# Flamingo block on one core: key rows in slots of 32, values made in strips, gate weights made once

**Trace summary.** One profiled execution on the slowest core, in us unless ns is written; L12 is line 12 of the kernel. 1 busy time (PEld: TensorE's weight loads), 2 busy tenths in 40 slices (PEclk: granted clock), 3 DMA queues, 4 the chain that ended last, 5 costly groups with the idle time before them and its releaser, 6 DMA issues.

```text
span 565.2 us, 15846 instructions
## 1 busy us (share of the span) xinstructions
PE 450.5 (80%) x4773; PEld 350.8 (62%) x4774; DVE 351.7 (62%) x1360; ACT 217.6 (39%) x622; POOL 245.0 (43%) x375
## 2 busy tenths in 40 slices
PE   7898888998697899999569878787766799999300
PEld 4665555665576699999236555454546699999200
DVE  4677876656458366666426786777545565666493
ACT  4444443223141244444042443333323466666121
POOL 5432654344355054555210234554346144445356
PEclk9799987567655899999965997778875899999755
DMA  7690000000000122222200001000010122222241
GB/s 212 223 323 17 21 21 15 7 20 21 20 21 26 23 67 66 68 67 58 69 19 21 20 21 30 29 21 21 20 58 25 38 62 67 65 64 63 72 118 56
DMA packets 38668, 31.91 MB, mean 56 GB/s; under 512 B 6984, under 2 KB 32245, under 8 KB 38613
## 3 DMA queue, kind: packets, MB, share of 16 engines
q1 hardware_dynamic: 34069, 21.81, 13.7%
q0 software_dynamic: 4544, 9.38, 5.0%
HBM read 20.22 MB, written 10.95 MB: 55 GB/s over the span
## 4 chain that ended last, share of the span: by engine, by line
PE 58%; DVE 18%; issue 7%; ACT 4%; POOL 3%; DMA 3%; another core or an unknown queue 2%; PEld 2%; SPq 1%; PEldq 1%; POOLq 1%; ACTq 0%; DVEq 0%
PE bank L698 54%; PE bank L701 4%; DVE room L1327 3%; DVE mx L1304 3%; ACT room L1093 2%; PEld bank L698 2%; DVE x L1289 1%; DMA o_rows<-room,ids 1%; DVE room L1337 1%; POOL wa L675 1%; PEldq L343 1%; DMA gate<-in_L_ffn_gate_w 1%; POOL xg_rows L586 1%; SPq L427 1%
## 5 line engine op out<-in xcount | busy, mean ns | idle before, releaser
L626 POOL DMA_INDIRECT o_rows<-room,ids x78 | 78.2, 1003 | 101.2 <-issue 44.8
L698 PE MATMUL bank<-room 128*128 128x128 f32 x624 | 85.2, 280 | 2.5 <-issue 2.2
L698 PE MATMUL bank<-wa,room 128*128 x624 | 82.8, 276 | 1.2 <-ACT room L1154 1.1
L586 POOL DMA_INDIRECT xg_rows<-xfa,slots x64 | 64.5, 1008 | 41.2 <-DVE cum L1398 22.7
L698 PEld LDWEIGHTS bank<-room 128*128 128x128 f32 x624 | 77.2, 195 | 5.4 <-ACT room L1159 2.6
L698 PEld LDWEIGHTS bank<-wa,room 128*128 128x128 f32 x624 | 76.2, 192 | 1.6 <-issue 1.5
L1029 ACT ACTIVATE room<-bank 128x128 f32<-128x128 f32 (+1 forms) x110 | 31.2, 283 | 96.6 <-PE bank L701 94.2
L1304 DVE TENSOR_REDUCE mx<-bank 128x4 f32<-128x324 f32 x128 | 54.4, 487 | 21.0 <-PE bank L698 21.0
L1093 ACT ACTIVATE room<-bank 108x384 f32<-108x384 f32 x128 | 52.3, 493 | 29.1 <-PE bank L698 28.4
L1464 DVE COPY room<-wa 128x512 f32 x78 | 33.4, 428 | 40.2 <-issue 32.0
L1159 ACT ACTIVATE room<-bank,b_cols 128x128 f32<-128x128 f32 x156 | 44.6, 369 | 27.9 <-PE bank L698 20.8
(11 more groups left out here) (190 smaller groups left out, 746.9 us busy)
## 6 DMA issues: line engine op xcount, KB each, us to landing
room<-xg_rows SPq DMA_DIRECT2D x78, 65.0 KB
wa<-in_L_ffn_w SPq DMA_DIRECT2D x1, 2048.0 KB, 9.8
wb<-in_L_ffn_W SPq DMA_DIRECT2D x1, 2048.0 KB, 15.8
ob<-o_rows SPq DMA_DIRECT2D x32, 64.0 KB, 2.0
wb<-o_rows SPq DMA_DIRECT2D x6, 256.0 KB, 4.3
o_rows<-room,ids POOLq DMA_INDIRECT x78
x<-in_x SPq DMA_DIRECT2D x4, 256.0 KB, 4.5
xg_rows<-xfa,slots POOLq DMA_INDIRECT x64
```

The costliest lines, as they stand in the source:

```text
L586: pool.indirect_dma_start(out=xg_dram, in_=xfa[:, at, :], in_offset=None, out_offset=bass.IndirectOffsetOnAxis(ap=slots[:, at, k:k + 1], a ...
L626: pool.indirect_dma_start(out=o_dram[l], in_=o_sb[t.slot(UN)][:, :], in_offset=None, out_offset=bass.IndirectOffsetOnAxis(ap=ids[t.slot(UN ...
L698: return pe.matmul(out_, lhsT, rhs, start=start, stop=stop)
```

**Starting point.**

| | before |
|---|---|
| time, median of 3 | 572.78 us (570.7 to 576.19) |
| profiled execution, its time | 566.92 us |
| its span | 565.2 us |
| TensorE matmul busy | 450.5 us (80%) |
| TensorE weight load busy | 350.8 us (62%) |
| VectorE busy | 351.7 us (62%) |
| ScalarE busy | 217.6 us (39%) |
| GpSimd busy | 245.0 us (43%) |
| mean granted clock of TensorE | 0.812 |

**Reference program.**

```python
# xattn, per layer: 16 heads of 8 features; the context is the same in both layers
Q = ln(x) @ Wq;  K = ctx @ Wk;  V = ctx @ Wv            # layer 1 adds biases
attn = softmax(einsum('bqhd,bkhd->bhqk', Q, K) * SCALE)
x = x + tanh(g_xattn[l]) * (einsum('bhqk,bkhd->bqhd', attn, V) @ Wo)
# ffn, per layer: the two best of 8 experts per token
logits = ln(x) @ gate
w = softmax over the two largest logits
x = x + tanh(g_ffn[l]) * sum over the two of w * (act(xn @ W1[e]) @ W2[e])
# layer 0: gelu; layer 1: relu, biases, and a layer norm with gamma and beta around the sum
```

**Modification.** The slots become 32 rows wide (27 used, the rest zero), so that a window fills 128 partitions and a slot is one 32-partition strip. Values are no longer spread before the product: for each window and slot one product of 32 context rows with 32 columns of Wv writes one strip, and VectorE's masked copy repeats the result for the four heads. The copies on GpSimd (`cx`) are gone. Four batches of values are made early, and one per step after them. The gate weights (exponential, sum, reciprocal) are made once per layer, behind the steps. The running counts move from VectorE to GpSimd. The expert number is written straight into the row. The statistics of one sequence are taken in every step instead of two in every other step.

```diff
 KS = 25
-M = G * KC
-V_EARLY = ((), ((0, 1), (1, 2), (2, 3), (3, 0)), ((4, 6), (5, 7)), ((6, 7),), ((7, 7),))
-VE = sum(len(v) for v in V_EARLY)
+SL = 32
+M = G * SL
+W = NC * G * KC
+VE = 4
...
                 part_ = keep[:, lo:hi, :].rearrange("p c (j d) -> p c j d", j=G)
-                fill(part_, [[0, hi - lo], [-KC, G], [0, HD]], -first, 1, ALU.is_ge, 0.0)
-                fill(part_, [[0, hi - lo], [KC, G], [0, HD]], KC - 1, -1, ALU.is_ge, 0.0)
+                fill(part_, [[0, hi - lo], [-SL, G], [0, HD]], -first, 1, ALU.is_ge, 0.0)
+                fill(part_, [[0, hi - lo], [SL, G], [0, HD]], KC - 1, -1, ALU.is_ge, 0.0)
+            link(pool.tensor_copy(keep_v[:, :, :, :], keep[:, :, :].unsqueeze(2).to_broadcast([M, NC, G, G * HD])))
+            link(pool.memset(kz[:, :, :, :].rearrange("p b c (j k) -> p (b c j) k", j=G)[:, :, KC:SL], 0.0))
...
                         eps_, r_, q_, nq = (rstd[:, k, :] for k in range(4))
+                        two = mv[:, s.slot(UN):s.slot(UN) + 2, :]
...
                         S["xn"].wait(pool, s.back(1))
-                        rsqrt(rs, of, r_, eps_, mv[:, :, 1], mhalf[:, 0:2])
+                        rsqrt(rs, of, r_, eps_, two[:, :, 1], mhalf[:, 0:2])
                         rs.wait(pool, of, 2)
-                        pool.tensor_tensor(q_, mv[:, :, 0], r_, ALU.mult).then_inc(rs.sem, 1)
+                        pool.tensor_tensor(q_, two[:, :, 0], r_, ALU.mult).then_inc(rs.sem, 1)
...
                         pool.tensor_scalar(nq, q_, -1.0, None, ALU.mult).then_inc(rs.sem, 1)
+                    if live_pair(b6):
+                        cu = S["cu"]
+                        S["rk"].wait(pool, b6)
+                        pool.tensor_tensor(cum[:, :], cum[:, :], mb[:, 0, :], ALU.add).then_inc(cu.sem, 1)
+                        cu.wait(pool, b6, 1)
+                        pool.tensor_tensor(cum[:, :], cum[:, :], mb[:, 1, :], ALU.add).then_inc(cu.sem, 1)
...
                     if live_pair(ready) and (ready.c == B - 1) == (ready is b6):
-                        S["f4"].wait(pool, ready, 4)
+                        S["f4"].wait(pool, ready)
...
-            def spread(n):
-                if 4 <= n < VE + 4:
-                    pool.wait_ge(v_made, n - 3)
-                elif VE + 4 <= n < B + 4:
-                    pool.wait_ge(c_made, NC * (n - 3 - VE))
-                elif n >= B + 4:
-                    pool.wait_ge(v_made, VE + n - 3 - B)
-                src = ctxT[:, n % B * KL:(n % B + 1) * KL]
-                pool.tensor_copy(cx[n % UN][:, :, :].rearrange("p c (j k) -> p c j k", j=G), windows(src, 1, G))\
-                    .then_inc(cx_made, 1)
-            SPREADS = {0: (0, 1, 2, 3), 1: (4, 5), 2: (6, 7), 3: (8, 9), 4: (10, 11), 8: (12,), 9: (13,), 11: (14,), 12: (15,),
-                       B + 1: (B, B + 1), B + 2: (B + 2, B + 3), B + 3: (B + 4, B + 5), B + 4: (B + 6, B + 7)}
...
                 if s == 0:
-                    hear(pool, "ones")
-                    for g in range(3):
-                        hear(pool, f"ctxS{g}")
-                for n in SPREADS.get(s, ()):
-                    spread(n)
-                if s == 2:
...
                 steps(attention(l), more if l == 0 else lambda s: None)
-                if l == 0:
-                    for b in range(8, B):
-                        spread(B + b)
...
-            def v_chunk(l, b, c, o):
-                return mm(o[0:M, :], cx[b % UN][:, c, :], wv[l][:, :])
...
-                pe.wait_ge(cx_made, B * l + b + 1)
+                cols = wv[l][:, :].rearrange("p (g j d) -> p g j d", g=G, j=G)
                 for c in range(NC):
-                    ins = v_chunk(l, b, c, o[:, c * D:(c + 1) * D])
+                    rows32 = ctxT[:, b * KL + c * KS:b * KL + c * KS + SL]
+                    for j in range(G):
+                        ins = mm(o[SL * j:SL * (j + 1), c * G * HD:(c + 1) * G * HD], rows32, cols[:, :, j, :])
...
                         unread(bank[2][:, :], 4)
-                    waits = {3: "kzd0_0", 2: "woS", 4: "kza0_1", 5: "kzd0_2"}
-                    for b, o in V_EARLY[s] if s < len(V_EARLY) else ():
-                        if b in waits:
-                            hear(pe, waits[b])
-                        if b > 5:
-                            pe.wait_ge(v_kept, b)
-                        vals(0, b, bank[o])
+                    if s == 1:
+                        for b in range(VE):
+                            vals(0, b, bank[2][:, b * NC * G * HD:])
...
                         rows32 = slice(32 * g, 32 * g + 32)
-                        mm(bank[g][:, 0:NC * M], q_s[b.slot(2)][rows32, :],
-                           kz[rows32, b.c, :, :]).then_inc(S["sc"].sem, 1)
+                        mm(bank[g][:, 0:W], q_s[b.slot(2)][rows32, :],
+                           kz[rows32, b.c, :, :].rearrange("p c (j k) -> p (c j) k", j=G)[:, :, 0:KC]).then_inc(S["sc"].sem, 1)
...
                     if l == 0:
-                        pe.wait_ge(v_kept, max(min(b.c + 1, VE), 5))
-                        if b.c >= VE:
-                            pe.wait_ge(c_kept, NC * (b.c - VE + 1))
+                        pe.wait_ge(v_kept, b.c + 1)
                     elif b.c == 0:
-                        pe.wait_ge(v_kept, VE + B)
+                        pe.wait_ge(v_kept, 2 * B)
...
-                def more_values(s, k):
-                    for vb, vc, o in late_chunks(s.c)[k:k + 1]:
-                        pe.wait_ge(v_kept, VE)
-                        pe.wait_ge(cx_made, vb + 1)
-                        v_chunk(0, vb, vc, o).then_inc(c_made, 1)
+                def more_values(s):
+                    if late_batch(s.c) is not None:
+                        if late_batch(s.c) == VE:
+                            hear(pe, "kzd0_2")
+                        pe.wait_ge(v_kept, late_batch(s.c))
+                        vals(0, late_batch(s.c), bank[7][:, 288:])
...
                 steps(attention(l), more(l))
-                S["f4"].wait(pe, Step(B - 1), 6)
+                S["cu"].wait(pe, Step(B - 1))
+                S["f4"].wait(pe, Step(B - 1), 1)
...
                     layers[0]["x2"].wait(pe, Step(B - 1))
-                    free = {9: VE + 7, 10: VE + 8, 15: VE + 9}
-                    names = {11: "kza1_0", 12: "kza1_1", 14: "gate1S"}
-                    for b, o in ((8, 5), (9, 3), (10, 4), (11, 0), (12, 1), (13, 6), (14, 2), (15, 5)):
-                        if b in free:
-                            pe.wait_ge(v_kept, free[b])
-                        if b in names:
-                            hear(pe, names[b])
-                        vals(1, b, bank[o])
+                    for b in range(8, B):
+                        vals(1, b, bank[5 if b < 13 else 6][:, (b - 8) % 5 * NC * G * HD:])
...
                 if l == 0:
-                    pe.wait_ge(v_kept, VE + 11)
+                    pe.wait_ge(v_kept, B + 8)
...
                 def step(s):
-                    b1, b2, b3, b4, b6 = (s.back(n) for n in (1, 2, 3, 4, 6))
-                    if live_pair(b6):
-                        S["f3"].wait(act, b6, 9)
-                        act.activation(gexp[:, :], gap[:, :], ACT.Exp).then_inc(S["ew"].sem, 1)
+                    b1, b2, b3, b4 = (s.back(n) for n in (1, 2, 3, 4))
...
                 steps(attention(l), more(l))
+                layers[l]["f3"].wait(act, Step(B - 1))
+                say(act.activation(gexp[:, :], gap[:, :], ACT.Exp), f"gexp{l}")
...
-                dve.tensor_tensor(v_s[:, b, :, :].rearrange("p c (g e) -> p c g e", g=G),
-                                  src[0:M, 0:NC * D].rearrange("p (c g e) -> p c g e", c=NC, g=G),
-                                  keep[:, :, :].unsqueeze(2).to_broadcast([M, NC, G, G * HD]), ALU.mult)\
+                dve.tensor_tensor(v_s[:, b, :, :].rearrange("p c (g j d) -> p (c g) j d", g=G, j=G),
+                                  src[:, 0:NC * G * HD].rearrange("p (q d) -> p q d", d=HD).unsqueeze(2)
+                                  .to_broadcast([M, NC * G, G, HD]),
+                                  keep_v[:, :, :, :].rearrange("p c g (j d) -> p (c g) j d", j=G), ALU.mult)\
...
                 link(dve.memset(ctxT[C:C + 1, :], 1.0))
+                link(dve.memset(ctxT[0:C, B * KL:B * KL + SL], 0.0))
...
                         dve.wait_ge(ld[f"x{n.c // 4}"], 16)
-                    S["rs1"].wait(dve, Step((n.c | 1) - 2))
-                    norm_stats(S["ln1"], n, x[:, seq(n)], stats[n.slot(2)][:, :], mv[:, n.slot(2), :], 0)
+                    S["rs1"].wait(dve, Step((n.c | 1) - UN))
+                    norm_stats(S["ln1"], n, x[:, seq(n)], stats[n.slot(2)][:, :], mv[:, n.slot(UN), :], 0)
...
                         dve.reciprocal(den[:, :], bank[6][:, T:2 * T]).then_inc(rc.sem, 1)
-                    for vb, vc, o in late_chunks(s.c) if l == 0 else ():
-                        dve.wait_ge(c_made, NC * (vb - VE) + vc + 1)
```

(118 more changed lines are left out.)

**Outcome.** Slower: a run takes 0.77% more time than it did.

The changed kernel takes 573.38 us (median of 42 runs, 569.1 to 576.41) where the kernel before takes 572.88 us (42 runs, 563.48 to 582.59). The ratio is 1.0077 with a 95% interval of 1.006 to 1.0094; it leaves out executions more than 1.5% above the fastest of the same kernel, which are 25 of the 42 of the kernel before and none of the changed one, while the medians of all lie 0.1% apart. The change makes the kernel no faster, and by that ratio at most 0.8% slower. The traced executions lie further apart than that (spans of 565.2 us before and 574.9 us after): the one before was among the short ones of its kernel, the one after the longest of its own. So of the 9.7 us between the two traces the runs bear out at most some 4 us.

The account below looks back on a forecast made before the run. TensorE was taken to set the pace of attention and the hand-over to the experts. Gains of 1, 3, 5, 7, 3 and 2 us, together 21 us, gave 551 us, range 536 to 566 us.

Parts of the forecast that it names:

- The value products: Value products of both layers on TensorE: a batch, 1.3 us before, would take 0.4 to 1.2 us with 32 moving columns.
- The hand-over to the experts: Between layer 0's attention and the experts: without GpSimd's copy, TensorE's eight value batches run under the scatters, gaining 7 us.
- The drain of layer 0: End of layer 0's attention: eight value batches lie among dependent work at a clock of 0.55; gain 5 us.
- Statistics once a step fill a wait for TensorE: Attention steps: statistics taken once a step fill a wait for TensorE; gain 2 us.
- GpSimd's sums and pads: Sums and pads on GpSimd, priced at nothing because they have slack.
- Four batches leave the start: Start of the kernel: four value batches leave it, gaining 3 us of 5, as loads run beside them.
- VectorE's six operations fewer: VectorE loses six operations a pair, 16 us in all; 3 us counted as gain, the rest lying under TensorE.
- a trade of value products: Twelve late attention steps: each trades two thirds of an old batch for a whole new one; 0 to 4 us, say 1.
- The rival that was named: Layer 1's attention: TensorE's clock falls from 0.80 to 0.55, adding 37 us, kernel 589 us; any slower end had chance 0.06.

**Why the prediction was wrong.**

The prediction was 551 us, with 536 to 566 us as the range; the kernel took 573.4 us, where the kernel before took 572.9 us.

The main cause: the change moves GpSimd's indirect DMAs (four scatters per pair of sequences, 4.9 us together) onto the stretch of the attention step in which TensorE has its groups of many small products, and under them TensorE takes, by the stamps, mostly four to six small products each 0.74 us. One such group is the 24 products with `keep` that make the softmax denominators; it takes 0.9 us by itself, and under the scatters it is through only when they are, up to 4.9 us after its stamped start. VectorE, which takes the reciprocal of the denominators, waits with it, and ScalarE behind that. With the scatters held back until the step's scores are through, and nothing else altered, the changed kernel took 552.6 us, 21 us less. With layer 1's scatters taken out of its steps, those steps took 104.0 us in place of 128.7 us. The move of the statistics is enough to bring the scatters forward: that part alone, put into the kernel before, made it 592.8 us, 19 us longer. It is not the only part that does so: with the statistics alone put back, the changed kernel took 569.6 us, only 4 us less, and which other part is at work was not separated.

Step by step:

- The value products, forecast at 0.4 to 1.2 us a batch from the 48 ns of products beside each other: right. They cost 0.60 us a batch, 19.1 us of TensorE in place of 41.1 us.
- The hand-over to the experts: "The copy goes, so the batches run under the scatters: 7 us". The size came, by another way. From the end of layer 0's last scatter to the experts' first product it took 8.1 us in place of 15.2 us. But under the scatters the value products came at four or five each 0.74 us, and 124 of the 192 ran behind the last scatter, in 1.94 us: they are short, and wait for no copy. (The forecast read 175.75 us as the end of the copies; that was the first of eight, and the last ended at 181.83 us.)
- The drain of layer 0, where eight batches lie among dependent work: 5 us forecast. This step failed. From the last addition to x to the end of the last scatter it took 21.4 us before and 21.6 us after, in the other traces too.
- "Statistics once a step fill a wait for TensorE: 2 us": this step failed worst. The statistics do stand in a wait of VectorE. But in the kernel before their late place was also what kept GpSimd's scatters behind the scores, since GpSimd works on the statistics before it scatters. The order of GpSimd's work was not looked at; "GpSimd's sums and pads I price at nothing, for they have slack" took an engine with slack for one that cannot cost anything.
- "Four batches leave the start: 3 us": not seen. The first addition to x came at 33.29 us in place of 30.78 us; over all traces it came at 30.1 to 31.5 us without the change and at 28.8 to 33.3 us with it.
- VectorE's six operations fewer, 3 us forecast: the work went (14 us less busy), and the time went into its waits for the reciprocal, 58.1 us in place of 33.2 us. The attention steps, from which this, the statistics and a trade of value products (1 us) were to take 6 us, got 5.2 us longer in layer 0 and 6.7 us longer in layer 1 in the two traces.
- The rival that was named, TensorE's clock falling to 0.55 in layer 1: it did not happen. The steps of layer 1 had 0.81 before and 0.80 after. Eight more products per step raised the clock of layer 0's steps from 0.76 to 0.84, and the kernel took 578.7 us, longer. The clock's mean is lower under the scatters (0.80 in layer 1, 0.88 without them), so some of their cost may be paid through it; how much was not separated.

Most of the gain that was forecast is there once the scatters are out of the way: with the scatters held back the changed kernel is 3.6% faster than the kernel before (ratio 0.964, 0.958 to 0.971). The kernel before gains 0.9% from the same hold (568.7 us), so the rest of the change is worth about 2.7%, some 15 us of the 21 us forecast. That the 552.6 us lie so near the 551 us of the forecast is in part luck, as the hold's own gain is in them.

Open is by what way the scatters slow TensorE. By the stamps the bits in which products start have nearly one cadence (mostly 0.70 to 0.77 us) for products of 32 and of 128 moving columns alike, which speaks for a bound on instructions rather than on data; that is argued, not shown. The Trainium skill, page "SBUF — State Buffer", section "SBUF: two separate sides", states that TensorE's access to that memory never waits for another engine or a DMA. No run here tests that; if it holds, the bound lies elsewhere.

**What to carry to other kernels.**

Before moving work between steps, ask what it was holding back on the other engines: a wait that looks idle can be what keeps a DMA out of the way. In a kernel with indirect DMAs from GpSimd, place them over stretches in which TensorE has a few long products or waits anyway, and not over groups of many small ones. An engine with slack can still set when another engine's work is held up, so its order of work belongs in the forecast. When a change frees 22 us of TensorE and the time stays, look for the wait that grew, and then for what lies beside it on the engines that are not on the chain.

**What the runs showed of the hardware.**

- While GpSimd issued indirect DMAs (0.95 to 1.2 us each, four in 4.9 us), TensorE took, by its stamps, mostly four to six small products each 0.74 us, of 32 and of 128 moving columns alike; 0.7 us behind the last one it ran freely again.
- The stamps of TensorE's records did not show this for the group that was waited for: 24 products were stamped 0.86 us, and the engine that waited for the last of them was released 4.9 us after the first had started (393.61 to 398.53 us).
- The first products of a group under the scatters often pass at full rate by the stamps: 13 of 24 `keep` products took 0.89 us, and the other eleven came over the next 2.4 us. Groups of eight long products (324 columns) took 0.83 or 1.46 us in the kernel before, under scatters and without them.
- Products of 32 moving columns, four strips side by side, were stamped 124 in 1.94 us, 16 ns apiece.
- A higher granted clock did not mean a shorter time: 0.84 with 132.2 us for layer 0's steps, which had eight more products each, 0.76 with 128.3 us without these.
